# Mixture-of-experts stage of a vision-transformer kernel: blocks of 128 rows of one expert against steps of two units of 64 rows of two experts

## The chip, the cores and the metric

The kernel runs on one NeuronCore of a Trainium2 chip, in float32. The metric is the device time of one launch in microseconds, lower is better.

## The reference

An image tower: patches are embedded, one retention block (attention without softmax) and its gated MLP follow, then a mixture of experts. There are 64 sequences of 37 tokens, 2368 tokens of 256 numbers. The part around the change is the last one:

```python
topk_w, topk_i = lax.top_k(masked_scores, K)            # K = 6 of E = 64 experts
topk_w = topk_w / (topk_w.sum(axis=-1, keepdims=True) + 1e-08)
comb = jnp.zeros((T, E), x.dtype).at[jnp.arange(T)[:, None], topk_i].add(topk_w)
h = jax.nn.silu(jnp.einsum('th,eih->eti', x, eg_w)) * jnp.einsum('th,eih->eti', x, eu_w)
routed = jnp.einsum('eti,ehi,te->th', h, ed_w, comb)
return (shared + routed).reshape(B, S, H)
```

Each of the 2368 x 6 = 14208 pairs of token and expert needs two products of 256 by 128 (gate and up), SiLU of the one times the other, and a product of 128 by 256 (down), weighted by the router's share.

## The kernel before, in words

The program is written out by hand for each engine; engines wait for each other on semaphores. Embedding, retention and MLP fill the first 415 us. While the router runs, GpSimd scatters every token's row (256 numbers and 18 of bookkeeping, `ROW` = 274) into `x_slots` in device memory, sorted by expert (`scatter`, L479). Then VectorE builds tables of blocks (L1386 to L1425): a block is 128 rows of one expert, and `tabs` holds for each block its expert and the place of its rows.

The 174 blocks (`NBLK`) are laid out in 6 lanes (`LANES`) of 29 (`LANE`). Lane q has one weight buffer `moe_w[q]`; consecutive blocks of a lane mostly have the same expert, and then the weights stay: the table entry carries +64, and the weight DMA is skipped by its condition. Blocks are worked through lane by lane in turn, block b in lane b mod 6. Per block:

- SP (`load_pair`, L378): for two blocks at a time it reads the table entries (L381), waits until `down` of the block six back has ended (`y_done`, L386), and issues the weight DMA (384 KB, L387), which is skipped if the expert is the same.
- ScalarE's queue (`load_rows`, L693): issues the DMA of the block's 128 rows into `xg`, a ring of `RING` = 8, eight blocks ahead (L700).
- TensorE (loop at L1042): `gate_up(b)`, then the transposes `turn_rows(b + 2)` (L1018), then `down(b - 1)`. In `gate_up` the weights are the stationary side (128 columns) and the 128 tokens move; the hidden values thus come out with the hidden index on the partitions, as `down` needs them.
- ScalarE: `gate_silu(b)` (L683), `rows_turned(b + 2)` (L677: transposed rows out of PSUM), `weighted(b - 1)` (L691: result times the router's share).
- VectorE: `product(b)` (L1432), and for two blocks at a time `extras` (L1451 to L1455), the row's weights and the places to send to.
- GpSimd: `send(b)` (L511), an indirect DMA of the 128 result rows into `y_tok`.

After that come the shared expert and the sum over the six results of each token (`shared_in`, `shared_out`, `combine`), up to the end. All matmuls go through `mm` (L731), so they share that line; the profile's tiles `W` and `bank` are all of the on-chip memory and of PSUM.

Of the kernel before, what the change touches and what calls it, by code (L numbers as in the profile page):

```python
# [23 lines left out]
F32 = mybir.dt.float32  # L24
# [38 lines left out]
assert FULL % 2 == 0 and 0 < REST <= 64 and NBLK % 2 == 0  # L63
# [33 lines left out]
def build(nc, a, out):  # L97

    with ExitStack() as ctx:
# [10 lines left out]
        y_tok = nc.dram_tensor("y_tok", (TRASH + NBLK, D), F32, kind="Internal").ap()  # L110
# [79 lines left out]
        le, lb = (carve([128, 2, NE]) for j in range(2))  # L190
        bcol = carve([128, 2])
        ecol, scol, ccol, jcol = (carve([128, 2]) for j in range(4))
# [19 lines left out]
        own = carve([128, LANE, LANES])  # L212
        inval = carve([128, LANE, LANES], I32)
        bcs = carve([128, 8, 128])
        rowf, same = (carve([1, NBLK]) for j in range(2))
        used[0] += -used[0] % 4
        tabs = carve([1, LANE, LANES, 2], I32)
# [14 lines left out]
        for name in ("weights", "posrow", "zero_rows", "setup",  # L232
# [13 lines left out]
                     "xgT_done", "xgT_ready", "gu_done", "sg_ready", "hb_ready", "y_done", "ys_ready",  # L246
# [19 lines left out]
        def bc(ap, axis, n):  # L266
# [7 lines left out]
                  (bcol[:, :], a["c_bcol"]),  # L274
# [49 lines left out]
        def _(sp):  # L324
# [65 lines left out]
            for b in range(0, NBLK, 2):  # L390
                load_pair(b)

            for b in range(YRING):
                sp.wait_ge(y_sent[b], 16 * len(range(b, NBLK, YRING)))
# [17 lines left out]
        def _(pool):  # L412
# [100 lines left out]
            for b in range(NBLK):  # L513
                send(b)
# [1030 lines left out]
```

## Time and profile before

| | us |
|---|---|
| median of 3 runs | 808.61 (807.78 to 810.40) |
| the profiled execution | 808.63 |
| its span, first to last instruction | 806.8 |

| engine | busy us | share of the span |
|---|---|---|
| TensorE, matmuls | 723.7 | 90% |
| TensorE, weight loads (beside the matmuls) | 633.6 | 79% |
| VectorE | 424.9 | 53% |
| ScalarE | 341.0 | 42% |
| GpSimd | 349.1 | 43% |

The expert stage is the stretch from the first transposes of token rows at 453.72 us to 732.24 us. Shares over the whole span mix stages; what a change of one stage is worth is read in that stage's own windows.

### The profile page before, as it was taken

To read this page: it belongs to the slowest core of one execution; us is meant where nothing else is said; L and a number is where in the kernel's file an instruction comes from. 1 tells how busy PE (TensorE), PEld (TensorE's weight loads), DVE (VectorE), ACT (ScalarE), POOL (GpSimd) and SP (SyncE) were. 2 spreads that over 40 slices of the span, in tenths; PEclk is the share of its full clock that TensorE was granted. 3 is DMA by queue.
4 is the path that set the end of the run, shared out by engine and by line. 5 is a ranking of instruction groups with operands and counts; after the bars stand their busy time and mean duration, and the time that the engine had idled before them with its cause. 6 is when DMAs were issued, how large, how long until landed. Compare 5 with 4: busy or idle time off the path is not lost. (4 is left out here: it accounts for less than half of the span.)

```text
span 806.8 us, 16639 instructions
## 1 busy us (share of the span) xinstructions
PE 723.7 (90%) x5214; PEld 633.6 (79%) x5214; DVE 424.9 (53%) x1525; ACT 341.0 (42%) x852; POOL 349.1 (43%) x415
## 2 busy tenths in 40 slices
PE   6997999999989999999941399999999999997775
PEld 4876888888768888888831399999999999996664
DVE  0325566565445677777656144444444444444886
ACT  0001544344434444454420166666666656662000
POOL 1016322121011477777777056666656566662000
PEclk9998999999989999999985599999999999999997
DMA  5889832222100122222223556677766565645883
GB/s 175 259 238 272 225 93 84 88 82 87 45 0 1 41 92 87 90 87 89 92 99 110 175 150 178 215 227 226 227 203 182 163 185 166 177 122 218 282 264 106
DMA packets 77946, 119.00 MB, mean 147 GB/s; under 512 B 13084, under 2 KB 61221, under 8 KB 77862
## 3 DMA queue, kind: packets, MB, share of 16 engines
q1 hardware_dynamic: 32816, 57.05, 23.0%
q10 hardware_dynamic: 31318, 30.68, 14.2%
q0 software_dynamic: 13728, 30.24, 10.5%
q8 instruction: 42, 0.69, 0.4%
q14 instruction: 42, 0.34, 0.2%
HBM read 126.20 MB, written 54.92 MB: 224 GB/s over the span
## 5 line engine op out<-in xcount | busy, mean ns | idle before, releaser
L731 PE MATMUL bank<-W 128*128 128x128 f32 (+13 forms) x4723 | 696.9, 324 | 40.6 <-DVE W L1469 16.5
L731 PEld LDWEIGHTS bank<-W 128*128 128x128 f32 (+8 forms) x4723 | 591.9, 175 | 124.5 <-issue 24.3
L511 POOL DMA_INDIRECT y_tok<-W x174 | 169.1, 972 | 120.2 <-issue 79.4
L488 POOL DMA_INDIRECT x_slots<-W x114 | 114.7, 1006 | 42.8 <-issue 31.8
L1432 DVE TENSOR_TENSOR W<-bank,W 128x128 f32<-128x128 f32 x174 | 50.8, 292 | 145.4 <-ACT W L683 143.4
L691 ACT ACTIVATE W<-bank,W 128x256 f32<-128x256 f32 x174 | 82.6, 475 | 91.4 <-PE bank L731 71.0
L1018 PE MATMUL bank<-W 128*128 128x128 f32 x348 | 67.5, 276 | 15.0 <-DMA W<-x_slots 15.0
L677 ACT ACTIVATE W<-bank 128x256 f32<-128x256 f32 x174 | 66.8, 385 | 32.6 <-issue 32.3
L1018 PEld LDWEIGHTS bank<-W 128*128 128x128 f32 x348 | 44.0, 142 | 15.8 <-issue 15.2
L1152 DVE TENSOR_TENSOR W<-bank,W 111x444 f32<-111x444 f32 x88 | 48.4, 612 | 12.4 <-PE bank L731 12.4
L620 ACT ACTIVATE W<-bank,W 114x256 f32<-114x256 f32 (+3 forms) x60 | 27.4, 458 | 60.3 <-PE bank L731 60.2
L466 POOL TENSOR_TENSOR W<-W 111x256 f32<-111x256 f32 x22 | 15.8, 717 | 84.0 <-DVE W L1098 84.0
L683 ACT ACTIVATE W<-bank 128x128 f32<-128x128 f32 x174 | 48.1, 276 | 5.5 <-PE bank L731 5.3
L1231 DVE SCALAR_TENSOR_TENSOR W<-bank,W 114x256 f32<-114x256 f32 (+3 forms) x60 | 26.9, 461 | 22.1 <-ACT W L620 21.9
L475 POOL TENSOR_TENSOR W<-W 128x2 f32<-128x2 f32 (+1 forms) x20 | 5.1, 254 | 74.6 <-DVE W L1203 74.5
L1088 DVE TENSOR_TENSOR W<-bank,W 111x256 f32 x22 | 9.4, 425 | 50.2 <-PE bank L731 34.4
L662 ACT ACT_TABLE_LOAD x1 | 1.3, 1283 | 73.7 <-PE bank L759 73.7
L723 ACT ACTIVATE W<-bank 128x512 f32<-128x512 f32 x10 | 6.0, 597 | 59.2 <-PE bank L731 59.2
L436 POOL TENSOR_TENSOR W<-W 111x16 f32<-111x16 f32 (+1 forms) x2 | 0.4, 216 | 59.6 <-DVE W L1090 59.6
L541 ACT ACTIVATE W<-bank,W 128x222 f32<-128x222 f32 x44 | 20.0, 536 | 11.7 <-PE bank L731 11.7
L1216 DVE TENSOR_SCALAR W<-W 128x256 f32<-128x256 f32 (+1 forms) x38 | 14.0, 410 | 16.5 <-POOL W L477 16.4
L886 PE MATMUL bank<-W 128*128 128x128 f32 (+1 forms) x76 | 12.2, 283 | 10.9 <-DVE W L1216 10.9
(152 smaller groups left out, 498.8 us busy)
## 6 DMA issues: line engine op xcount, KB each, us to landing
W<-in_moe SPq DMA_DIRECT2D x174, 384.0 KB
W<-x_slots ACTq DMA_DIRECT2D x174, 137.0 KB
W<-y_tok SPq DMA_DIRECT2D x18, 768.0 KB, 5.7
x_slots<-W SPq DMA_DIRECT2D x1, 8768.0 KB, 35.5
W<-in_patches SPq DMA_DIRECT2D x20, 333.0 KB, 6.7
y_tok<-W POOLq DMA_INDIRECT x174
x_rows<-W SPq DMA_DIRECT2D x22, 111.0 KB
h_rows<-W SPq DMA_DIRECT2D x22, 111.0 KB
```

Source lines behind the costliest of these rows:

```text
L488: pool.indirect_dma_start(x_slots, bass.IndirectOffsetOnAxis(ap=slot_i[0:n, t, k:k + 1], axis=0), x[0:n, t, :], None, bounds_check=NE * CA ...
L511: pool.indirect_dma_start(y_tok, bass.IndirectOffsetOnAxis(ap=idx_y[:, b // 2 % EXTRA, b % 2:b % 2 + 1], axis=0), ys[b % YRING], None, bou ...
L541: ins = act.activation(qm[p % 2][:, k, i, :], b[:, k * 2 * TP:(k + 1) * 2 * TP], ACT.Identity, bias=bqm[:, k, i:i + 1], scale=odd[:, i:i + 1])
L620: act.activation(su[j % 2][0:m, 0:c], bank[j % 3][0:m, 0:c], ACT.Silu, bias=col("b_u", j, m)).then_inc(S["su_ready"], 1)
L677: act.activation(xgT[b % 2].rearrange("p a b -> p (a b)"), bank[b % 2][:, 0:256], ACT.Copy).then_inc(S["xgT_ready"], 1)
L683: act.activation(sg[b % 2], bank[2 + b % 2][:, 0:128], ACT.Silu).then_inc(S["sg_ready"], 1)
L691: act.activation(ys[b % YRING], bank[6 + b % 2][:, 0:D], ACT.Copy, scale=dw[:, b // 2 % EXTRA, b % 2, 1:2]).then_inc(S["ys_ready"], 1)
L731: return pe.matmul(out_, lhsT, rhs, start=start, stop=stop)
L1018: ins = pe.transpose(bank[b % 2][:, k * 128:(k + 1) * 128], xg[:, b % RING, k * 128:(k + 1) * 128], ident)
L1152: dve.tensor_tensor(ss[u][:, r, :, :], bank[r][0:TP, 0:4 * TP].rearrange("p (a b) -> p a b", a=4), decay[:, r, :, :], ALU.mult).then_inc(S ...
L1231: dve.scalar_tensor_tensor(hT[0:m, j, 0:c], bank[j % 3][0:m, 256:256 + c], col("b_g", j, m), su[j % 2][0:m, 0:c], ALU.add, ALU.mult).then_ ...
L1432: dve.tensor_tensor(sg[b % 2], bank[2 + b % 2][:, 128:256], sg[b % 2], ALU.mult).then_inc(S["hb_ready"], 1)
```

## The change

Experts' rows are cut into units of 64 (`UNIT`), 288 of them (`NUNIT`) in 8 lanes of 36. A step takes the current units of two neighbouring lanes, 2t and 2t+1 (`TURN` = 4 pairs of lanes, 144 steps, `NSTEP`). In `gate_up` and `down` the tokens are now the stationary side, 64 columns for each unit: unit 0 writes PSUM partitions 0 to 63, unit 1 writes 64 to 127, and the weights move, 256 columns at a time. Hidden values now come out with tokens on the partitions, so a transpose (`turn_hidden`, TensorE) and a copy out of PSUM (`hidden_turned`, VectorE) are added ahead of `down`, and `down` and `weighted` are put off by one more step. The rows of a step are loaded by two DMAs of 64 rows: SP issues the first half (`load_first`), ScalarE the second (`load_second`). SP's weight loads wait for the `down` four steps back. The tables get three columns of 128 units in place of two, and nine transposes in place of eight.

```diff
-LANES = 6
+LANES = 8
+UNIT = 64
 NREAL = SEQS * SEQ
-NBLK = (NREAL * TOPK + NE * 127) // 128
-LANE = -(-NBLK // LANES)
-NBLK = LANE * LANES
+NUNIT = -(-(NREAL * TOPK + NE * (UNIT - 1)) // UNIT)
+LANE = -(-NUNIT // LANES)
+NUNIT = LANE * LANES
+TURN = LANES // 2
+NSTEP = LANE * TURN
...
-            def load_pair(b):
-
-                i, q = divmod(b, LANES)
-                _, at = nc.values_load_multi_w_load_instructions(
-                    tabs[0:1, i, q:q + 2, :].rearrange("p q c -> p (q c)"), engines=[mybir.EngineType.SP], min_val=0, max_val=NE * CAP,
-                    skip_runtime_bounds_check_because="the table is clamped to the experts and to the rows of the slots")
-                for u in range(2):
-                    if i > 0:
-                        sp.wait_ge(S["y_done"], b + u - LANES + 1)
-                    sp.dma_start(moe_w[q + u], a["moe"][bass.ds(at[2 * u] % NE, 1), :, :].rearrange("a p n -> p (a n)"),
-                                 cond=(at[2 * u] < NE) if i > 0 else None).then_inc(w_loaded[q + u], 16)
+            def entry(s):
+
+                i, t = divmod(s, TURN)
+                return nc.values_load_multi_w_load_instructions(
+                    tabs[0:1, i, t, :], engines=[mybir.EngineType.SP], min_val=0, max_val=NE * CAP,
+                    skip_runtime_bounds_check_because="the table is clamped to the experts and to the rows of the slots")[1]
+
+            def load_weights(s, at):
+
+                t = s % TURN
+                if s >= TURN:
+                    sp.wait_ge(S["y_done"], s - TURN + 1)
+                for w in range(2):
+                    sp.dma_start(moe_w[2 * t + w], a["moe"][bass.ds(at[2 * w] & (NE - 1), 1), :, :].rearrange("a p n -> p (a n)"),
+                                 cond=(at[2 * w] < NE) if s >= TURN else None).then_inc(w_loaded[2 * t + w], 16)
+
+            def load_first(s, at):
+
+                if s >= RING:
+                    sp.wait_ge(S["xgT_done"], s - RING + 1)
+                    sp.wait_ge(S["extras_ready"], (s - RING) // 2 + 1)
+                sp.dma_start(xg[0:UNIT, s % RING, :], x_slots[bass.ds(at[1], UNIT), :]).then_inc(x_loaded[s % RING], 16)
             sp.wait_ge(S["tabs_ready"], 1)
-            for b in range(0, NBLK, 2):
-                load_pair(b)
+            for s in range(TURN):
+                load_weights(s, entry(s))
+            sp.wait_ge(S["rows_scattered"], 16 * TOPK * NW)
+            sp.wait_ge(S["zero_rows"], 32)
+            for s in range(TURN):
+                load_first(s, entry(s))
+            for s in range(TURN, NSTEP):
+                at = entry(s)
+                load_first(s, at)
+                load_weights(s, at)
...
-                    act.wait_ge(S["y_done"], b - 1)
+                    act.wait_ge(S["hbT_done"], b - 1)
...
+            def load_second(b):
+
+                i, t = divmod(b, TURN)
+                at = nc.values_load(tabs[0:1, i, t, 3:4], engines=[mybir.EngineType.Activation], min_val=0, max_val=NE * CAP,
                                     skip_runtime_bounds_check_because="the table is clamped to the rows of the slots")
                 if b >= RING:
                     act.wait_ge(S["extras_ready"], (b - RING) // 2 + 1)
-                act.dma_start(xg[:, b % RING, :], x_slots[bass.ds(at, 128), :]).then_inc(x_loaded[b % RING], 16)
+                act.dma_start(xg[UNIT:128, b % RING, :], x_slots[bass.ds(at, UNIT), :]).then_inc(x_loaded[b % RING], 16)
...
-                if b >= 1:
-                    weighted(b - 1)
+                if b >= 2:
+                    weighted(b - 2)
...
+            def halves(b):
+
+                return [(w, moe_w[2 * (b % TURN) + w]) for w in range(2)]
+
             def gate_up(b):
-                i, q = divmod(b, LANES)
-                pe.wait_ge(w_loaded[q], 16 * (i + 1))
+                for w in range(2):
+                    pe.wait_ge(w_loaded[2 * (b % TURN) + w], 16 * (b // TURN + 1))
                 pe.wait_ge(S["xgT_ready"], b + 1)
                 if b >= 2:
                     pe.wait_ge(S["hb_ready"], b - 1)
-                for s in range(2):
-                    for k in range(2):
-                        at = k * 256 + s * 128
-                        ins = mm(bank[2 + b % 2][:, s * 128:(s + 1) * 128], moe_w[q][:, at:at + 128], xgT[b % 2][:, k, :], k == 0, k == 1)
+                for k in range(2):
+                    for w, weight in halves(b):
+                        ins = mm(bank[2 + b % 2][w * UNIT:(w + 1) * UNIT, 0:256], xgT[b % 2][:, k, w * UNIT:(w + 1) * UNIT],
+                                 weight[:, k * 256:(k + 1) * 256], k == 0, k == 1)
                 ins.then_inc(S["gu_done"], 1)
 
-            def down(b):
+            def turn_hidden(b):
                 pe.wait_ge(S["hb_ready"], b + 1)
                 if b >= 2:
+                    pe.wait_ge(S["hbT_ready"], b - 1)
+                pe.transpose(bank[4 + b % 2][:, 0:128], sg[b % 2], ident).then_inc(S["hbT_done"], 1)
+
+            def down(b):
+                pe.wait_ge(S["hbT_ready"], b + 1)
+                if b >= 2:
                     pe.wait_ge(S["ys_ready"], b - 1)
-                mm(bank[6 + b % 2][:, 0:256], sg[b % 2], moe_w[b % LANES][:, 512:768], True, True).then_inc(S["y_done"], 1)
+                for w, weight in halves(b):
+                    ins = mm(bank[6 + b % 2][w * UNIT:(w + 1) * UNIT, 0:256], hT2[b % 2][:, w * UNIT:(w + 1) * UNIT],
+                             weight[:, 512:768], True, True)
+                ins.then_inc(S["y_done"], 1)
 
             pe.wait_ge(S["own_ready"], 1)
             turn_rows(0)
             turn_rows(1)
-            for b in range(NBLK + 1):
-                if b < NBLK:
+            for b in range(NSTEP + 2):
+                if b < NSTEP:
                     gate_up(b)
-                if b + 2 < NBLK:
+                if b + 2 < NSTEP:
                     turn_rows(b + 2)
-                if b >= 1:
-                    down(b - 1)
-
-
-            pe.wait_ge(S["ys_ready"], NBLK)
+                if 1 <= b <= NSTEP:
+                    turn_hidden(b - 1)
+                if b >= 2:
+                    down(b - 2)
...
+                dve.scalar_tensor_tensor(tabs[:, :, :, 2 * w], by_step(same, w), float(NE), by_step(rowf, w), ALU.mult, ALU.add)
+                ins = dve.tensor_copy(tabs[:, :, :, 2 * w + 1], by_step(j_row[0:1, :], w))
+            ins.then_inc(S["tabs_ready"], 1)
...
+            def hidden_turned(b):
+                dve.wait_ge(S["hbT_done"], b + 1)
+                if b >= 2:
+                    dve.wait_ge(S["y_done"], b - 1)
+                dve.tensor_copy(hT2[b % 2], bank[4 + b % 2][:, 0:128]).then_inc(S["hbT_ready"], 1)
...
-            for b in range(NBLK):
-                product(b)
-                if b % 2 == 0 and b + 2 < NBLK:
+            for b in range(NSTEP + 1):
+                if b >= 1:
+                    hidden_turned(b - 1)
+                if b < NSTEP:
+                    product(b)
+                if b % 2 == 0 and b + 2 < NSTEP:
                     extras(b // 2 + 1)
```

How SP's program reads: the names are those of the lines in the code, `W<-in_moe` is a weight load, `W<-x_slots` a load of token rows, `TENSOR_LOAD` reads the table, and `y_done` counts the ends of `down`. SP in the middle of the expert stage before, two pairs of blocks:

```order
L387 ISA [waits y_done]
L387 DMA W<-in_moe 128x768
L387 ISA [waits y_done]
L387 DMA W<-in_moe 128x768
L381 TENSOR_LOAD W
L387 ISA [waits y_done]
L387 DMA W<-in_moe 128x768
L387 ISA [waits y_done]
```

and SP in the changed kernel, from one load of token rows to just past the next:

```order
L406 DMA W<-x_slots 64x274
L398 REGISTER_ALU [waits y_done]
L398 ISA
L398 DMA W<-in_moe 128x768
L398 REGISTER_ALU
L398 ISA
L398 DMA W<-in_moe 128x768
L388 TENSOR_LOAD W
L406 ISA
L406 DMA W<-x_slots 64x274
L398 REGISTER_ALU [waits y_done]
```

The wait for `y_done` and both weight loads of a step now stand between the row loads of two consecutive steps; before, no row load was in SP's program.

TensorE in the expert stage before, a step from one `gate_up` to the next (four matmuls, two transposes, `down`):

```order
L731 MATMUL bank<-W 128x128 [waits hb_ready,xgT_ready,w_loaded3]
L731 MATMUL bank<-W 128x128 x3
L1018 MATMUL bank<-W 128x128 [waits xgT_ready,x_loaded3]
L1018 MATMUL bank<-W 128x128
L731 MATMUL bank<-W 128x256 [waits ys_ready,hb_ready]
```

and in the changed kernel:

```order
L758 MATMUL bank<-W 64x256 [waits xgT_ready,hb_ready,w_loaded3,w_loaded2]
L758 MATMUL bank<-W 64x256 x3
L1045 MATMUL bank<-W 128x128 [waits xgT_ready,x_loaded7]
L1045 MATMUL bank<-W 128x128
L1068 MATMUL bank<-W 128x128 [waits hbT_ready,hb_ready]
L758 MATMUL bank<-W 64x256 [waits ys_ready,hbT_ready]
L758 MATMUL bank<-W 64x256
```

The transposes of token rows, which wait for `x_loaded`, now stand ahead of one more transpose and of `down`, whose end is what `y_done` counts.

## Rows read from the trace of the kernel before

**Rows 1.** Windows: busy us (x instructions) of PE, PEld, DVE, ACT, POOL; clock; DMA share; GB/s.

```profile
460.00:730.00 270.00, 268.52 (x2072) 258.54 (x2071) 117.36 (x603) 174.33 (x517) 165.86 (x171) 0.99 0.61 182
```

**Rows 2.** Timeline of the expert stage: start us, duration us, engine, line, what.

```profile
453.72 0.66 PE L1018 MATMUL bank<-W 128*128 128x128 f32 x2 [14.86 <-DMA W<-x_slots]
...
464.30 0.38 PE L1018 MATMUL bank<-W 128*128 128x128 f32 x2
...
487.44 0.38 PE L1018 MATMUL bank<-W 128*128 128x128 f32 x2
487.67 1.49 PE L731 MATMUL bank<-W 128*128 128x256 f32 x10
488.99 0.38 PE L1018 MATMUL bank<-W 128*128 128x128 f32 x2
...
487.07 0.35 SPq L387 DMA_DIRECT2D W<-in_moe  x1
...
488.62 0.07 SPq L387 DMA_DIRECT2D W<-in_moe  x1
...
451.43 2.81 ACTq L700 DMA_DIRECT2D W<-x_slots  x4
...
600.62 0.34 ACTq L700 DMA_DIRECT2D W<-x_slots  x1
...
732.24 0.95 PEld L731 LDWEIGHTS bank<-W 128*128 128x128 f32 x5 [0.97 <-ACT W L691]
```

**Rows 3.** The chain that ended last, matmuls of the shared expert, 24 passes.

```profile
744.97 5.47 PE bank L731 x24
```

**Rows 4.** Waits from 455 to 735 us: us in total, times, longest.

```profile
PEld bank L731 <- DMA W<-in_moe: 0.2, 1, 0.2
...
PE bank L1018 <- DMA W<-x_slots: 0.2, 1, 0.2
```

**Rows 5.** Timeline of TensorE's weight loads in the retention stage, 128 to 131.3 us.

```profile
128.76 0.73 PEld L731 LDWEIGHTS bank<-W 111*32 111x32 f32 x32 [0.29 <-issue]
129.66 1.43 PEld L731 LDWEIGHTS bank<-W 128*128 128x128 f32 x8 [0.17 <-issue]
```

**Rows 6.** SP's lines L387 and L381, 460 to 700 us: duration ns min/median/max.

```profile
L387 SPq FUSED_REGOPS  x152: 227/228/241, 463.5 to 698.8; - x152
L387 SPq DMA_DIRECT2D W<-in_moe x152: 73/73/348, 463.9 to 699.1; - x152
...
L381 SPq TENSOR_LOAD <-W x76: 293/299/611, 465.6 to 699.2; - x76
```

**Rows 7.** ScalarE's queue, line L700, 460 to 700 us, the same columns.

```profile
L700 ACTq FUSED_REGOPS  x153: 37/37/37, 460.9 to 698.7; - x153
L700 ACTq MOVE W<-x_slots x153: 29/29/29, 460.9 to 698.7; - x153
```

**Rows 8.** DMA: median us to landing; ScalarE's queue from 601.4 to 602.5 us.

```profile
W<-x_rows SPq DMA_DIRECT2D x18, 128.0 KB, 2.1
...
q10 hardware_dynamic: 144, 0.14, 47.7%
```

**Rows 9.** Windows around changes of the clock, columns as in rows 1.

```profile
791.00:798.00 7.00, 4.36 (x27) 3.57 (x26) 5.61 (x13) 1.20 (x2) 0.00 (x0) 1.00 0.43 111
798.00:806.00 8.00, 1.97 (x4) 0.75 (x4) 4.23 (x9) 0.00 (x0) 0.00 (x0) 0.50 0.08 26
...
228.00:231.40 3.40, 3.14 (x8) 2.37 (x9) 0.00 (x0) 1.62 (x3) 0.00 (x0) 0.50 0.00 0
231.40:235.00 3.60, 3.60 (x20) 2.84 (x19) 0.86 (x2) 2.33 (x5) 0.00 (x0) 1.00 0.00 0
```

**Rows 10.** Groups of TensorE from 416 to 463 us, at half clock: busy us, mean ns.

```profile
L1018 PE MATMUL bank<-W 128*128 128x128 f32 x8 | 2.6, 430 | 15.0 <-DMA W<-x_slots 15.0
...
L731 PE MATMUL bank<-W 128*128 128x256 f32 x2 | 1.1, 634 | 0.0
```

**Rows 11.** SP's DMA queue: packets, MB, share; 488.25 to 490.15, then 455 to 735.

```profile
q1 hardware_dynamic: 144, 0.39, 66.8%
...
q1 hardware_dynamic: 4032, 11.01, 12.0%
```

More of the change, by code:

```diff
@@ L62 @@
 FAR = 1 << 20
-assert FULL % 2 == 0 and 0 < REST <= 64 and NBLK % 2 == 0
+assert FULL % 2 == 0 and 0 < REST <= 64 and NSTEP % 2 == 0 and 2 * UNIT == 128 and NUNIT <= 3 * 128
 FRING = 4
@@ L189, in build @@
         nbi = carve([128, NE], I32)
-        le, lb = (carve([128, 2, NE]) for j in range(2))
-        bcol = carve([128, 2])
-        ecol, scol, ccol, jcol = (carve([128, 2]) for j in range(4))
+        le, lb = (carve([128, 3, NE]) for j in range(2))
+        bcol = carve([128, 3])
+        in_unit = carve([128, 2])
+        trow = carve([1, LANE, TURN])
+        ecol, scol, ccol, jcol = (carve([128, 3]) for j in range(4))
         xn = [xn_pair[:, u, :] for u in range(2)]
@@ L211, in build @@
         ys = [carve([128, D]) for p in range(YRING)]
[L212 to L215, printed above, removed]
+        hT2 = [carve([128, 128]) for p in range(2)]
+        own = carve([128, LANE, TURN])
+        inval = carve([128, LANE, TURN], I32)
+        bcs = carve([128, 9, 128])
+        rowf, same = (carve([1, NUNIT]) for j in range(2))
+        padf = carve([1, LANE, TURN])
         used[0] += -used[0] % 4
-        tabs = carve([1, LANE, LANES, 2], I32)
+        tabs = carve([1, LANE, TURN, 4], I32)
         dw = carve([128, EXTRA, 2, 2])
@@ L511, in send @@
                 pool.indirect_dma_start(y_tok, bass.IndirectOffsetOnAxis(ap=idx_y[:, b // 2 % EXTRA, b % 2:b % 2 + 1], axis=0),
-                                        ys[b % YRING], None, bounds_check=TRASH + NBLK - 1, oob_is_err=False).then_inc(y_sent[b % YRING], 16)
-            for b in range(NBLK):
+                                        ys[b % YRING], None, bounds_check=TRASH + NSTEP - 1, oob_is_err=False).then_inc(y_sent[b % YRING], 16)
+            for b in range(NSTEP):
                 send(b)
@@ L1007, in _ @@
             pe.wait_ge(S["tables_bc"], 1)
-            for j in range(8):
-                ins = pe.transpose(bank[6 + j // 4][:, j % 4 * 128:j % 4 * 128 + 128], bcs[:, j, :], ident)
+            for j in range(9):
+                ins = pe.transpose(bank[4 + j // 3][:, j % 3 * 128:j % 3 * 128 + 128], bcs[:, j, :], ident)
             ins.then_inc(S["bc_turned"], 1)
             def turn_rows(b):
-                pe.wait_ge(x_loaded[b % RING], 16 * (b // RING + 1))
+                pe.wait_ge(x_loaded[b % RING], 32 * (b // RING + 1))
                 if b >= 2:
@@ new lines, in _ @@
+            e_row, j_row, c_row = (bank[4 + k][:, 0:NUNIT] for k in range(3))
+            do(dve.tensor_copy(rowf, e_row[0:1, :]))
+            do(dve.tensor_tensor(same[:, 1:NUNIT], rowf[:, 1:NUNIT], rowf[:, 0:NUNIT - 1], ALU.is_equal))
+            do(dve.memset(same[:, 0::LANE], 0.0))
+            for w in range(2):
+                dve.scalar_tensor_tensor(tabs[:, :, :, 2 * w], by_step(same, w), float(NE), by_step(rowf, w), ALU.mult, ALU.add)
+                ins = dve.tensor_copy(tabs[:, :, :, 2 * w + 1], by_step(j_row[0:1, :], w))
@@ new lines, in _ @@
+            ins.then_inc(S["tabs_ready"], 1)
+            for w in range(2):
+                mine = slice(w * UNIT, (w + 1) * UNIT)
+                dve.tensor_copy(own[mine, :, :], by_step(e_row[mine, :], w))
+                do(dve.tensor_scalar(inval[mine, :, :], by_step(c_row[mine, :], w), in_unit[mine, 0:1], float(INVALID), ALU.is_gt, ALU.mult))
+            do(dve.tensor_scalar(padf, by_step(c_row[0:1, :], 0), 0.0, None, ALU.is_gt))
+            dve.scalar_tensor_tensor(inval[0:1, :, :], trow, float(TRASH), padf, ALU.add, ALU.mult).then_inc(S["own_ready"], 1)
@@ L1458, in _ @@
             extras(0)
-            for b in range(NBLK):
-                product(b)
-                if b % 2 == 0 and b + 2 < NBLK:
+            for b in range(NSTEP + 1):
+                if b >= 1:
+                    hidden_turned(b - 1)
+                if b < NSTEP:
+                    product(b)
+                if b % 2 == 0 and b + 2 < NSTEP:
                     extras(b // 2 + 1)
```

62 lines of the change are left out of this document (27 added, 35 removed).

## The prediction

> **What bounds the kernel now.** The profiled execution took 808.63 us, 806.8 of them span, and agrees with the median of the runs (808.61), so the sum below is made against it. The windows by stage come first. From 460 to 730 us TensorE is busy 268.5 of 270 us at a granted clock of 0.99, while VectorE has 117, ScalarE 174 and GpSimd 166 us [rows 1]: the expert stage is bound by TensorE. The timeline then gives the step: transposes of step b+2 and the ten matmul passes that follow come round every 1.54 us (487.44 and 488.99, rounded up), and a float32 matmul is two passes [rows 2]. Twenty-four passes of 256 columns take 5.47 us, of which 0.38 is the last one's whole record, so a pass of 256 columns costs 0.221 us and, from the step, one of 128 columns 0.11; two transposes, recorded as 0.38 together where one alone is 0.27, cost 0.108 each [rows 2, 3]. Sum: 2 x 0.108 + 8 x 0.11 + 2 x 0.221 = 1.54. Last, the waits of that stage: TensorE waits 0.2 us for weights and 0.2 us for token rows in all, once it has started [rows 4]. Transfers are hidden, and what hides them is distance: rows are asked for eight steps ahead by ScalarE, weights when the `down` six blocks back has ended.
>
> **What TensorE's own work becomes.** 174 blocks become 144 steps of two units of 64 rows. A step has 2 transposes (0.22 us), a third for the hidden activations (0.11), 8 passes of `gate_up` and 4 of `down`, all 256 columns wide but only 64 wide in the array. If the two halves run side by side, 12 passes cost 6 x 0.221 = 1.33; one after the other, 2.65. Nearest row: the attention's strips of 32 columns. 32 weight loads, that is 16 matmuls of 111 columns on four strips, pass in 0.73 us [rows 5]; one after the other they would need 32 x 0.09 = 2.9. So strips run together in float32, and I take side by side, with the serial price kept for the range. Going into and out of strips costs something: the load of 128 columns behind them comes after 0.17 us of idleness and can't hide [rows 5]; I take 0.2 us a change (bounds 0 and 0.3), two changes a step. TensorE alone: 0.33 + 1.33 + 0.4 = 2.05 us (1.65 without changes of mode, 3.4 serial), against 268.5 / 144 = 1.86 where nothing would be won. So even TensorE alone is likelier to lose 25 us than to win.
>
> **What SP gets to do decides.** SP now issues the first half of each step's rows, and in program order: rows of s, then a wait for `down(s-4)`, weights of s, rows of s+1. Rows of s+1 thus stand behind a wait for `down(s-4)`, which TensorE runs at the end of its iteration s-2, and `turn_rows(s+1)` needs them in iteration s-1, after `gate_up(s-1)` alone. The ring of eight is of no use to this half: 0.88 us of cover. Behind the late `turn_rows(s+1)` on TensorE stand `turn_hidden(s-2)` and `down(s-3)`, and the end of `down(s-3)` is what lets SP go on. It is a closed loop, once a step:
> - End of `down` to SP: 0.03 (the two passes of `down` from 487.67 end at 488.27, and the skipped weight DMA is at 488.62 with 0.26 of register work ahead of it) [rows 2, 6].
> - Two weight entries, mostly skipped: before, each is 0.228 + 0.029 + 0.073 us and gaps, 0.40 [rows 6]; now the remainder by 64 is an AND, and ScalarE's register step without a remainder takes 0.037 [rows 7]. 2 x 0.3 = 0.6 (0.42 to 0.8).
> - Table entry of the next step: 0.30 and a gap, 0.33 [rows 6]. Address and move: 0.13 [rows 6, 7].
> - Issue to landing of 64 rows: no row shows it. 128 rows took 2.3 us at the stage's start (451.43 to 453.72), 128 KB of x_rows 2.1 [rows 2, 8]. In the steady state 128 rows issued at 600.62 are moved by 602.5, under 1.9 us, with, I estimate, about 0.8 of traffic [rows 2, 8]; half of them would be 1.4. I take 1.7 (1.4 to 2.3), nearest the steady row.
> - TensorE until the next `down` ends, at full clock: wake 0.05, exposed load 0.11, three transposes 0.32, change 0.2, second slot of `down` 0.22, its record 0.38: 1.28 (1.0 without the change, 1.7 with `down` serial).
>
> Sum 2.8 + 1.28 = 4.1 us a step. TensorE is then busy about 2.2 of 4.1 us, which puts its clock in question. When it was busy 4.36 of 7.00 us (791 to 798) the granted clock went from 1.00 to 0.50 (2.4 to 1.2 GHz); it rose again after 3.14 busy of 3.40 at 0.50 [rows 9]. At 1.2 GHz the records are 0.43 and 0.63 us long [rows 10], TensorE's part of the loop becomes 0.05 + 0.2 + 3 x 0.22 + 0.3 + 0.43 + 0.63 = 2.3, and the step 5.1, with TensorE busy some 3.7 of it. Neither level looks stable to me, so I take the middle, 4.6 us a step.
>
> Over the 175 steps of rows 1 ScalarE is busy 1.0 us a step, VectorE 0.67 and GpSimd 0.95; VectorE gets one copy of 128 x 128 more, ScalarE nothing, so all stay beside a step of 4 us [rows 1]. Sending fewer, equally large blocks back is free for the same reason.
>
> **Weights.** Run on the given inputs, the reference's router fills 29 experts. Laid out in 6 lanes of 29 blocks that makes 34 loads, 28 after the first six, and the trace has 4032 packets in the stage, at 144 a load just those 28 [rows 11]. In 8 lanes of 36 units it makes 35: 8 at the start and 27 in 26 of the steps. Such a load moves for 1.9 us [rows 11] and takes 0.35 to issue instead of 0.07 [rows 2]; weights of s have the whole of iteration s-1 to land, 4.6 us against 3.4 from the `down` to the last packet, so TensorE doesn't wait for them. But the rows of s+1 follow them in the same queue: issue 0.27 and some 0.65 of queueing, 26 x 0.9 = 24 us (7 for the issue alone, 57 with the whole transfer).
>
> **Start and end.** The first token rows are asked for at 451.43, when the six first loads have moved [rows 2]; two more of at most 1.9 us are +3 us, the wider tables on VectorE and TensorE +2. The first three steps stay at 10.6 us (453.72 to 464.30) [rows 2]; of the 146 iterations (two drain) 139 lie in the loop and the last four take 2.05 each, 8 us.
>
> **Sum.** Outside the stage (before 453.72 and after TensorE's next work at 732.24 [rows 2]): 808.6 - 278.5 = 530.1. Then 530.1 + 5 + 10.6 + 139 x 4.6 (639.4) + 24 + 8 = 1217 us. I forecast **1215 us**.
>
> **Rivals.**
> - *The loop, at one clock.* 4.1 a step all through gives 1148, 5.1 gives 1287. Same mechanism; within the forecast, chance 0.82 in all.
> - *The loop with the halves not side by side.* For it: no row has two strips of 64 columns. Against: [rows 5]. `down` is two slots longer in the loop, +0.44 at full, +0.86 at half clock, 139 x 0.6 = 83: 1300. Chance 0.05.
> - *Passes in strict order.* If the second pass of a matmul must start before the first pass of the other half's, one slot more per `down` lies in the loop, 139 x 0.3 = 42: 1259. [rows 5] speak against it: in that order at most two strips could run together and the 32 loads would need some 1.6 us, not 0.73. Chance 0.05. By the Trainium skill (TensorE: Matmul & The Clock Gate, "The mechanism" in the part on packing small matmuls) matmuls start and end strictly in program order; by that rule this rival would be the outcome, and the trace's 0.73 us doesn't bear it out for a float32 matmul of two passes.
> - *No loop, slower.* Should SP's rows come early enough after all, TensorE has 143 x 2.05 = 293 us and waits for weights: 3.6 us from `down` to landing against 1.85 of one iteration, 1.75 each in some 20 of the 26 steps, 35 us. 530 + 5 + 10.6 + 293 + 35 = 874. Chance 0.05: nothing but a misreading of the order would make it so.
> - *Faster.* No loop, no wait for weights, free changes of mode: 143 x 1.65 = 236, so 782. It decides at `down` to rows landed under 0.9 us; the shortest I can put together is 2.3. Chance 0.03.
>
> **Numbers.** Low end: all at full clock, landing 1.5, loads nearly free: 3.85 a step, 1104. High end: half clock, landing 2.0: 5.4 a step, 1329. I give 1110 to 1325; what is left out is the two cases without a loop and the tails. Within 0.3%, which is about what a measurement of this kernel can tell from no change, would take a coincidence of the last two: 0.01. Faster 0.03, slower 0.96.
>
> **What would show it.** Right: TensorE busy about half of the stage; its idle time in front of `turn_rows` (the transposes of token rows), put down to the DMA of x_slots, some 2 us in nearly every step; SP waiting for `down` every time; a step of 4 to 5 us, longer by about 1 us after a weight load; clock between 0.5 and 1. Passes on the two halves starting in pairs. Wrong: transposes that follow `gate_up` at once, steps of 2 us, or waits of TensorE for weights; a step above 5.5 would mean that a term of the loop is missing.

## The result, and the profile after

The changed kernel takes **1326.93 us** (median of 4 runs, 1323.89 to 1330.86) where the kernel before takes 808.33 in the same job (4 runs): 1.6415 times as long, 95% interval 1.6378 to 1.6452. The forecast was 1215, its range ended at 1325, so the time lies 2 us above the range. The profiled execution is the slowest of the four, 1330.86 us, 1329.0 of them span.

The page of the changed kernel: busy times, the 40 slices of TensorE's work and of its granted clock, and the chain of waits by engine and by line. L758 is the matmul, L1045 `turn_rows`, L1068 `turn_hidden`; SP issues weights in L398, reads the table in L388 and issues rows in L406.

```profile
PE 919.7 (69%) x5287; PEld 600.5 (45%) x5287; DVE 436.5 (33%) x1571; ACT 328.1 (25%) x762; POOL 320.1 (24%) x385
...
PE   7989998999996345556545565555556655555676
...
PEclk9989998999996566776576766665666666766888
...
DMA 25%; PE 22%; SPq 11%; issue 8%; DVE 1%; ACT 0%; POOL 0%; POOLq 0%; ACTq 0%
DMA W<-x_slots 25%; PE bank L758 14%; SPq L398 7%; PE bank L1045 6%; SPq L388 3%; PE bank L1068 2%; SPq L406 1%; DVE W L1528 0%; DVE W L1536 0%; ACT W L750 0%; DMA W<-y_tok 0%; DMA y_tok<-W 0%; SPq L405 0%; DVE W L1538 0%; DVE W L1539 0%
...
L1045 PE MATMUL bank<-W 128*128 128x128 f32 x288 | 83.5, 384 | 347.6 <-DMA W<-x_slots 347.6
...
W<-x_slots SPq DMA_DIRECT2D x144, 68.5 KB, 2.2
W<-x_slots ACTq DMA_DIRECT2D x144, 68.5 KB, 2.2
```

The first 12 slices show TensorE busy 70 to 90% and more, at a clock of 0.8 and above; from then on it is half busy at 0.5 to 0.7, up to the last three slices, which lie for the most part behind the expert stage. The chain reads like the loop of the prediction: a row transfer from x_slots, TensorE, SP's weight issue, SP's table entry, SP's row issue, and again the transfer. TensorE has waited 347.6 us for token rows in front of `turn_rows`.

The windows of the expert stage, columns as in [rows 1], and the waits of the same stretch:

```profile
460.00:1240.00 780.00, 450.65 (x2106) 216.42 (x2104) 123.67 (x631) 158.83 (x422) 134.52 (x139) 0.65 0.20 57
```

```profile
PEld bank L1045 <- DMA W<-x_slots: 434.8, 138, 5.0
...
PE bank L1045 <- DMA W<-x_slots: 329.2, 138, 4.4
```

and, over the whole span, what SP waits for ahead of its weight issues:

```profile
SPq L398 <- PE bank L758: 506.0, 140, 10.1
```

TensorE is busy 58% of 780 us, where it was busy 268.5 of 270 [rows 1], at a clock of 0.65 instead of 0.99; the 0.2 us of waiting for rows [rows 4] have become 329, in 138 of the 139 steps, and SP waits for `down` in every one of them. Nothing waits for weights.

One step by the timelines of TensorE, of its weight loads and of SP, 799 to 806.5 us, columns as in [rows 2]:

```profile
800.05 0.69 PE L1045 MATMUL bank<-W 128*128 128x128 f32 x2 [2.47 <-DMA W<-x_slots]
800.53 0.42 PE L1068 MATMUL bank<-W 128*128 128x128 f32 x1
800.88 2.83 PE L758 MATMUL bank<-W 128*64 128x256 f32 x12
805.75 0.69 PE L1045 MATMUL bank<-W 128*128 128x128 f32 x2 [2.03 <-DMA W<-x_slots]
```

```profile
800.88 0.30 PEld L758 LDWEIGHTS bank<-W 128*64 128x64 f32 x4 [0.33 <-issue]
801.37 0.24 PEld L758 LDWEIGHTS bank<-W 128*64 128x64 f32 x2 [0.19 <-issue]
801.80 0.24 PEld L758 LDWEIGHTS bank<-W 128*64 128x64 f32 x2 [0.19 <-issue]
```

```profile
802.40 0.54 SPq L398 DMA_DIRECT2D W<-in_moe  x2
803.50 0.49 SPq L406 DMA_DIRECT2D W<-x_slots  x1
```

The passes of the two halves start in pairs. The clock is at half here (a transpose pair is 0.69 long, at full clock 0.44). `down` is over at about 802.0 (its last pair starts at 801.37 and a pass of 256 columns at half clock is 0.63 long [rows 10]); SP is then released, issues two skipped weight DMAs, reads the entry and issues the rows at 803.50; TensorE turns them at 805.75. So: TensorE 1.97, SP 1.48, transfer 2.25, together 5.70 us.

What SP does in the step (lines L398, L388 and L406, 460 to 1240 us; duration in ns as minimum, median, maximum, then first and last start):

```profile
L398 SPq ALU_OP  x278: 32/33/43, 464.5 to 1239.1; - x139
L398 SPq FUSED_REGOPS  x278: 174/174/194, 464.6 to 1239.2; - x139
L398 SPq MOVE W<-in_moe x278: 29/29/38, 464.8 to 1239.4; - x139
L398 SPq DMA_DIRECT2D W<-in_moe x278: 73/82/357, 465.2 to 1239.5; - x139
```

```profile
L388 SPq TENSOR_LOAD <-W x139: 293/298/307, 465.8 to 1239.6; - x139
```

```profile
L406 SPq FUSED_REGOPS  x139: 37/42/42, 466.2 to 1240.0; - x139
L406 SPq MOVE W<-x_slots x138: 29/29/29, 466.2 to 1234.1; - x138
L406 SPq DMA_DIRECT2D W<-x_slots x138: 474/479/515, 466.3 to 1234.1; - x138
```

From the first to the last row issue are 137 steps in 767.8 us: 5.60 us a step. By the starts of TensorE's transposes, the 26 steps that hold a weight load take 6.43 us on average, the others 5.41 (median 5.61); the shortest of these take 4.7 to 4.8, at full clock.

### The profile page after: what moved, and what is told of

Read it like the earlier page. It is cut to its first block, busy times and chain, and to the rows that moved or that the text cites. A ratio compares the mean times of both kernels' runs of the same rounds, so it can differ in the third digit from the quotient of the medians.

```text
span 1329.0 us, 18067 instructions
## 1 busy us (share of the span) xinstructions
PE 919.7 (69%) x5287; PEld 600.5 (45%) x5287; DVE 436.5 (33%) x1571; ACT 328.1 (25%) x762; POOL 320.1 (24%) x385
## 3 DMA queue, kind: packets, MB, share of 16 engines
q1 hardware_dynamic: 44480, 67.55, 17.1%
## 4 chain that ended last, share of the span: by engine, by line
DMA 25%; PE 22%; SPq 11%; issue 8%; DVE 1%; ACT 0%; POOL 0%; POOLq 0%; ACTq 0%
DMA W<-x_slots 25%; PE bank L758 14%; SPq L398 7%; PE bank L1045 6%; SPq L388 3%; PE bank L1068 2%; SPq L406 1%; DVE W L1528 0%; DVE W L1536 0%; ACT W L750 0%; DMA W<-y_tok 0%; DMA y_tok<-W 0%; SPq L405 0%; DVE W L1538 0%; DVE W L1539 0%
## 5 line engine op out<-in xcount | busy, mean ns | idle before, releaser
L758 PE MATMUL bank<-W 128*64 128x256 f32 (+13 forms) x4711 | 806.3, 431 | 36.5 <-DVE W L1528 17.6
L758 PEld LDWEIGHTS bank<-W 128*64 128x64 f32 (+9 forms) x4711 | 523.5, 179 | 240.2 <-issue 138.4
L1045 PE MATMUL bank<-W 128*128 128x128 f32 x288 | 83.5, 384 | 347.6 <-DMA W<-x_slots 347.6
L537 POOL DMA_INDIRECT y_tok<-W x144 | 139.9, 971 | 667.9 <-ACT W L717 650.3
L1045 PEld LDWEIGHTS bank<-W 128*128 128x128 f32 x288 | 36.0, 176 | 456.2 <-DMA W<-x_slots 438.4
L1488 DVE COPY W<-bank 128x128 f32<-128x128 f32 x144 | 42.0, 292 | 348.5 <-PE bank L1068 348.5
L703 ACT ACTIVATE W<-bank 128x256 f32<-128x256 f32 x144 | 55.1, 383 | 404.7 <-PE bank L1045 404.5
L1507 DVE TENSOR_TENSOR W<-W 128x12 f32<-128x12 f32 x72 | 12.4, 172 | 316.6 <-issue 281.8
L717 ACT ACTIVATE W<-bank,W 128x256 f32<-128x256 f32 x144 | 68.2, 474 | 115.3 <-PE bank L758 115.3
L1068 PE MATMUL bank<-W 128*128 128x128 f32 x144 | 51.8, 360 | 0.0
L1482 DVE TENSOR_TENSOR W<-bank,W 128x128 f32<-128x128 f32 x144 | 40.4, 281 | 2.6 <-ACT W L709 2.5
L1068 PEld LDWEIGHTS bank<-W 128*128 128x128 f32 x144 | 27.4, 190 | 1.6 <-issue 1.1
## 6 DMA issues: line engine op xcount, KB each, us to landing
W<-x_slots SPq DMA_DIRECT2D x144, 68.5 KB, 2.2
W<-x_slots ACTq DMA_DIRECT2D x144, 68.5 KB, 2.2
```

Source lines behind the costliest of these rows:

```text
L537: pool.indirect_dma_start(y_tok, bass.IndirectOffsetOnAxis(ap=idx_y[:, b // 2 % EXTRA, b % 2:b % 2 + 1], axis=0), ys[b % YRING], None, bou ...
L703: act.activation(xgT[b % 2].rearrange("p a b -> p (a b)"), bank[b % 2][:, 0:256], ACT.Copy).then_inc(S["xgT_ready"], 1)
L717: act.activation(ys[b % YRING], bank[6 + b % 2][:, 0:D], ACT.Copy, scale=dw[:, b // 2 % EXTRA, b % 2, 1:2]).then_inc(S["ys_ready"], 1)
L758: return pe.matmul(out_, lhsT, rhs, start=start, stop=stop)
L1045: ins = pe.transpose(bank[b % 2][:, k * 128:(k + 1) * 128], xg[:, b % RING, k * 128:(k + 1) * 128], ident)
L1068: pe.transpose(bank[4 + b % 2][:, 0:128], sg[b % 2], ident).then_inc(S["hbT_done"], 1)
```

## The experiments

Two theories stood at the start. **The loop:** time is lost because SP issues the rows of s+1 behind its wait for `down(s-4)`. **TensorE itself:** the time goes into what the change does to TensorE (halves that do not overlap, changes of mode, lower clock from shorter work), and the wait for rows is a sign of it. Each run is compared with the kernel before in the same job (808.62, 808.89 and 807.85 us).

**e1_rows_ahead.** SP asks for rows four steps earlier in its program; everything else is as in the changed kernel.

```diff
-            for s in range(TURN):
+            AHEAD = 4
+            for s in range(TURN + AHEAD):
                 load_first(s, entry(s))
             for s in range(TURN, NSTEP):
-                at = entry(s)
-                load_first(s, at)
-                load_weights(s, at)
+                load_weights(s, entry(s))
+                if s + AHEAD < NSTEP:
+                    load_first(s + AHEAD, entry(s + AHEAD))
```

> The changed kernel, with SP asking for the rows of step s+4 right behind the weights of step s, so that no row load needed soon stands behind the wait for a down. Loop theory: the wait of TensorE for token rows is gone, the step is TensorE's own, 2.05 us at full clock, plus waits for weights in some 20 steps of 1.75 us: about 874 us (850 to 900). Rival, that the column halves and changes of mode themselves make the step long: it stays above 1200 us. In between, 950 to 1100, would mean that the weights or another wait take over.

938.78 us, 1.1625 times before (1.1578 to 1.1673): 388 us of the loss of 519 are gone, and no wait for x_slots is left. It stayed above the 850 to 900 expected, since two other things now bound it, in the windows of the stage and in its waits:

```profile
460.00:850.00 390.00, 314.69 (x2091) 161.18 (x2091) 123.06 (x629) 156.64 (x418) 133.14 (x137) 0.91 0.40 113
```

```profile
PEld bank L759 <- DMA W<-in_moe: 61.8, 60, 4.7
```

and in the timeline of the same kernel:

```profile
601.64 0.54 SPq L398 DMA_DIRECT2D W<-in_moe  x2
...
602.22 0.66 PEld L759 LDWEIGHTS bank<-W 128*64 128x64 f32 x8 [0.67 <-DMA W<-in_moe]
...
602.75 0.49 SPq L406 DMA_DIRECT2D W<-x_slots  x1
...
603.97 0.53 SPq L398 DMA_DIRECT2D W<-in_moe  x2
```

Even without a wait, SP needs 2.33 us a step (weight issues at 601.64 and 603.97) for two table reads, two weight entries and the row issue, more than TensorE's 1.93 (e5, below); the step is then SP's. And at real weight loads TensorE waits up to 4.7 us, because a lane's new weights are asked for when the `down` four steps back has ended, and that leaves about one step before they are needed.

**e7_before_sp_near and e8_before_sp_far.** The cross-check: the kernel *before*, with none of the new matmuls. SP issues 64 rows of each block in program order (entry, rows of b, wait for `down(b-BACK)`, weights of b), ScalarE the other 64. The two differ in one number, BACK, 3 in e7 and 6 in e8.

```diff
+BACK = 3
...
+            def load_weights(b, at):
+                q = b % LANES
+                if b >= LANES:
+                    sp.wait_ge(S["y_done"], b - BACK + 1)
...
+                sp.dma_start(xg[0:64, b % RING, :], x_slots[bass.ds(at[1], 64), :]).then_inc(x_loaded[b % RING], 16)
...
+            for b in range(LANES, NBLK):
+                at = entry(b)
+                load_first(b, at)
+                load_weights(b, at)
...
-                act.dma_start(xg[:, b % RING, :], x_slots[bass.ds(at, 128), :]).then_inc(x_loaded[b % RING], 16)
+                act.dma_start(xg[64:128, b % RING, :], x_slots[bass.ds(at + 64, 64), :]).then_inc(x_loaded[b % RING], 16)
```

> The kernel before with the loop alone: SP issues 64 of each block's 128 rows in program order with the weights, and waits for the down of three blocks back, as near as the changed kernel's wait. TensorE's work is the old one. Loop theory: a step of 0.03 + 0.45 + 0.33 + 0.13 + 2.2 for the landing + 1.0 on TensorE = 4.1 us at full clock, 4.9 at half: 808 + 174 x (4.1 to 4.9 - 1.54) = 1250 to 1395 us. Rival, that it takes the new TensorE work: near 808 us.

> As the run before, but SP waits for the down of six blocks back, as the kernel before does. Everything else (two row DMAs of 64, SP's order) is the same. Loop theory: four steps of distance, 6 us, cover the 3.1 us of entries and landing, so within 1% of 808 us. Rival, that splitting the row loads or SP's work for each block costs by itself: 830 us and more.

With the wait three back: 1359.29 us, 1.6789 times before (1.6726 to 1.6851). With the wait six back: 854.35 us, 1.0566 (1.0528 to 1.0604). The stage of the first, windows and waits:

```profile
460.00:1270.00 810.00, 445.51 (x2011) 382.15 (x2009) 113.72 (x587) 185.44 (x503) 163.21 (x168) 0.70 0.22 60
```

```profile
PEld bank L1045 <- DMA W<-x_slots: 407.2, 165, 4.8
```

and of the second:

```profile
460.00:765.00 305.00, 274.69 (x2011) 254.83 (x2011) 116.77 (x585) 160.09 (x501) 161.52 (x166) 0.99 0.56 160
```

```profile
PEld bank L1045 <- DMA W<-x_slots: 38.6, 47, 3.4
```

with SP's wait for `down` and its row issues in the same stretch (columns as in [rows 6]):

```profile
SPq L400 <- PE bank L758: 6.7, 3, 5.0
...
L407 SPq DMA_DIRECT2D W<-x_slots x165: 456/480/1085, 463.2 to 764.2; - x165
```

The same 2011 matmuls of the same shapes: in the one TensorE waits at nearly every block, at a clock of 0.70, in the other 47 times. Distance alone is worth 505 us, with no units, no halves and no change of mode. The theory of TensorE itself can't give that. The expectation for e8, within 1% of before, failed: the 46 us that it lost are what its rival named, 830 us and more. The trace says where they go. SP waits for `down` only three times, 6.7 us in all, and otherwise goes from one instruction to the next; still its row issues are (764.2 - 463.2) / 164 = 1.84 us apart on average, and never less than 1.68, beside TensorE's 1.54. SP has a row DMA more for each block, and a table read for every block instead of every second one. So SP's own program sets the pace of e8, 0.3 us a block slower than TensorE, some 50 us over 166 blocks by this estimate. The Trainium skill (DMA: Bandwidth & Descriptors, "Rules for kernel authors") advises against splitting a transfer over disjoint partition halves, since both halves share the same DMA engines. By that rule the split alone brings nothing; e8 was no faster with it, but as SP bounds it, no run here tests the rule.

**e5_weights_kept.** e1 with the condition of the weight DMA never true after the first load of a lane.

```diff
-                             cond=(at[2 * w] < NE) if s >= TURN else None
+                             cond=(at[2 * w] < 0) if s >= TURN else None
```

> Rows ahead, and no weights are loaded after the first eight (the condition never holds; experts are computed with the wrong weights, all else is the same). Weights theory: the waits for weights (62 us with a name and the half clock after them) go, steps lie between 1.93 and SP's 2.32: 820 to 880 us. Rival, that SP or mode changes alone make 939: no change.

816.91 us (9 runs, 814.02 to 820.26), 1.0095 times before (1.0069 to 1.0122), just under the expected range. In the stage TensorE never stops:

```profile
460.00:730.00 270.00, 270.00 (x2083) 150.77 (x2080) 129.34 (x626) 147.49 (x416) 132.17 (x136) 0.99 0.43 124
```

```profile
601.01 0.44 PE L1046 MATMUL bank<-W 128*128 128x128 f32 x2
601.29 0.27 PE L1069 MATMUL bank<-W 128*128 128x128 f32 x1
601.49 1.52 PE L759 MATMUL bank<-W 128*64 128x256 f32 x12
602.94 0.44 PE L1046 MATMUL bank<-W 128*128 128x128 f32 x2
```

This is the step of TensorE alone: 602.94 - 601.01 = 1.93 us. Twelve passes side by side are 6 x 0.221 = 1.33, three transposes 0.32; what is left, 0.28, I put down to the two changes of mode (between transposes on the whole array and passes on its halves), 0.14 us each. That is a subtraction, and it fits the starts: from the third transpose to the first pass on the halves it is 0.20 us (601.29 to 601.49), where a transpose costs 0.108. The Trainium skill (TensorEngine Tiling (Array Packing), "Key Properties") says that a change of the tiling mode drains TensorE. The trace agrees in so far as time is lost there; whether by draining or by the first weight load behind the change, it does not tell. The edit did more than intended: it also removed register work from SP's entries, so this run doesn't price the weight loads alone.

**e4_one_half.** e1 with both units in column half 0, one unit after the other, the second unit's sums in columns 256 to 511 of the same bank; so the second unit's results are not its own. Four matmuls ahead of the stage fill the banks.

```diff
-                        ins = mm(bank[2 + b % 2][w * UNIT:(w + 1) * UNIT, 0:256], xgT[b % 2][:, k, w * UNIT:(w + 1) * UNIT],
+                        ins = mm(bank[2 + b % 2][0:UNIT, w * 256:(w + 1) * 256], xgT[b % 2][:, k, w * UNIT:(w + 1) * UNIT],
...
-                    ins = mm(bank[6 + b % 2][w * UNIT:(w + 1) * UNIT, 0:256], hT2[b % 2][:, w * UNIT:(w + 1) * UNIT],
+                    ins = mm(bank[6 + b % 2][0:UNIT, w * 256:(w + 1) * 256], hT2[b % 2][:, w * UNIT:(w + 1) * UNIT],
```

> Rows ahead, but both units of a step use the same column half of the array, one after the other (the second unit's sums go to other columns of the bank; what is read out of the upper partitions is then not that unit's). If the halves do run side by side, as the strips of the retention stage do, this adds 6 x 0.221 = 1.33 us to TensorE's step of 1.93: 545 + 143 x 3.26 = 1011 and some 10 for weights, about 1020 us. If they never overlapped, nothing changes: 939 us. If only half of the passes pair, about 1000.

1022.33 us, 1.2639 (1.2585 to 1.2692), as expected; the stage:

```profile
460.00:930.00 470.00, 454.08 (x2089) 257.81 (x2089) 122.38 (x629) 157.86 (x418) 133.13 (x137) 1.00 0.33 94
```

Its undisturbed step is 3.22 us against 1.93, 1.29 more where six more slots make 6 x 0.221 = 1.33. The two halves run fully side by side in float32, two passes and all. Had the passes run in strict order, as one rival of the prediction has it, the twelve passes of a step would have taken seven slots on two halves, and one half would have added five, 1.1 us, and not 1.29.

**e2_filler.** The changed kernel with eight passes of 128 x 128 by 256 (four matmuls) more in each step, behind `gate_up`.

```diff
                 ins.then_inc(S["gu_done"], 1)
+                for _ in range(4):
+                    mm(bank[b % 2][:, 256:512], ident, sgu[:, 0, 0, :], True, True)
```

> The changed kernel with four more full-width matmuls (8 passes, 1.8 us at full clock) in each step between gate_up and the transposes of token rows, where TensorE waits anyway; their result is not used. Clock theory: TensorE stays at full clock, its part of the loop shrinks, the step falls from 5.54 to about 4.8 us, the time by some 105 us to about 1220, with more work done. Rival, that the low clock lies off the loop or that the filler stands in its way: 1327 us or more.

1268.62 us, 1.5708 (1.5652 to 1.5764): 58 us *less* than the changed kernel, though it does more. The theory asked for 105; the direction holds, the size doesn't. TensorE, and the stage:

```profile
800.07 0.44 PE L1045 MATMUL bank<-W 128*128 128x128 f32 x2 [0.95 <-DMA W<-x_slots]
...
800.54 3.44 PE L758 MATMUL bank<-W 128*64 128x256 f32 x20
804.87 0.44 PE L1045 MATMUL bank<-W 128*128 128x128 f32 x2 [0.89 <-DMA W<-x_slots]
```

```profile
460.00:1170.00 710.00, 556.40 (x3205) 355.44 (x3205) 122.30 (x624) 157.16 (x417) 133.48 (x137) 0.98 0.22 63
```

The clock is 0.98 instead of 0.65 and the step without a load 4.90 us on average instead of 5.41. So the loop at full clock is some 4.8 us, not 4.1: what separates it from the forecast is not the clock. Steps with a load take 6.01, 1.1 more.

**e6_sixteen_rows.** The changed kernel with SP fetching only 16 rows, ScalarE's queue the other 48 of the first unit.

```diff
-                sp.dma_start(xg[0:UNIT, s % RING, :], x_slots[bass.ds(at[1], UNIT), :])
+                sp.dma_start(xg[0:16, s % RING, :], x_slots[bass.ds(at[1], 16), :])
...
+                act.dma_start(xg[16:UNIT, b % RING, :], x_slots[bass.ds(at[1] + 16, UNIT - 16), :]).then_inc(x_loaded[b % RING], 16)
```

> The changed kernel, but SP's row load holds 16 of the unit's 64 rows; ScalarE's queue loads the other 48 well ahead. The loop is left as it is. If the landing of 2.24 us is latency and not transfer, as I now think, it falls by at most 0.3 us: 139 x 0.3 = 42, so 1285 to 1327 us. If it goes with the size, it falls by over 1 us: under 1190 us.

1244.39 us, 1.5388 (1.5296 to 1.5479), 83 us less than the changed kernel, between the sizes of the two theories. The page's landing times of its row DMAs:

```profile
W<-x_slots ACTq DMA_DIRECT2D x144, 68.5 KB, 2.2
...
W<-x_slots ACTq DMA_DIRECT2D x144, 51.4 KB, 1.8
...
W<-x_slots SPq DMA_DIRECT2D x144, 17.1 KB, 1.7
```

A quarter of the bytes lands 0.5 us sooner and no more: at 17.1 KB 1.7 us are left. The times count from the start of the issue, and 0.15 of the 0.5 is the issue itself, 0.33 us instead of 0.48. 0.5 x 139 = 70 us of the 83 are the landing; the rest I put down to a clock of 0.73 in the stage instead of 0.65. The Trainium skill (DMA: Bandwidth & Descriptors, "Anatomy of one DMA") gives a fixed cost of about 2.0 us for GpSimd's path, most of it for the confirmation at the end; here, through SP's and ScalarE's queues, the rows make it at most 1.7.

**e3_twelve_lanes.** e1 with twelve lanes, so that SP's wait is for the `down` six steps back, which gives weights three steps before they are needed instead of one; rows are asked for two steps ahead, so that the first six steps and two more fill the ring of eight.

```diff
-LANES = 8
+LANES = 12
...
-            AHEAD = 4
+            AHEAD = 2
```

> Rows asked for ahead (by two steps here, the ring holds eight) and twelve lanes of 24 units instead of eight of 36: a lane's weights may be loaded three steps before they are needed instead of one. Weights theory: what the run with rows ahead still waits for is the weights, and behind them SP, whose two table reads, two weight entries and one row issue make 2.3 us a step. Then TensorE's waits for weights go, and 143 x (1.93 to 2.32) + 545 = 820 to 880 us. Rival, that something else fills the gap: it stays at 939.

894.43 us, 1.1067 (1.1013 to 1.112), missing the 820 to 880. The waits for weights went, as meant, and waits for rows came back:

```profile
PEld bank L1046 <- DMA W<-x_slots: 71.9, 91, 2.6
...
PEld bank L759 <- DMA W<-in_moe: 5.5, 5, 1.9
```

SP's wait for `down` in the same stretch:

```profile
SPq L398 <- PE bank L759: 10.1, 1, 10.1
```

SP waits for `down` once; all other time it works, and its row issues are 2.48 us apart on average, never less than 2.3, beside TensorE's 1.93. It is SP's own program that makes rows late here; asking for them further ahead would not make it shorter.

**e9_ahead_kept.** All repairs together, shown against the changed kernel: twelve lanes, a ring of twelve, rows four steps ahead, and each table entry read once and kept.

```diff
-LANES = 8
+LANES = 12
...
-RING, YRING, EXTRA = 8, 4, 6
+RING, YRING, EXTRA = 12, 4, 6
...
-            for s in range(TURN):
-                load_first(s, entry(s))
+            AHEAD = 4
+            kept = {}
+            for s in range(TURN + AHEAD):
+                kept[s] = entry(s) if s >= TURN else None
+                load_first(s, kept[s] or entry(s))
             for s in range(TURN, NSTEP):
-                at = entry(s)
-                load_first(s, at)
-                load_weights(s, at)
+                load_weights(s, kept.pop(s))
+                if s + AHEAD < NSTEP:
+                    kept[s + AHEAD] = entry(s + AHEAD)
+                    load_first(s + AHEAD, kept[s + AHEAD])
```

> Everything that the runs so far point to: twelve lanes, rows asked for four steps ahead (a ring of twelve), and each table entry read once, so that SP has 2.0 us of work a step in place of 2.3. If waits for weights, for rows and for SP are all that lies above TensorE's own 1.93 us a step, 545 + 143 x (1.93 to 2.05) = 821 to 838 us, still slower than before. Rival, that transfers of weights keep colliding with rows: 860 us and more.

848.0 us, 1.0496 (1.0461 to 1.0531), between what was expected and the rival. TensorE in its stage:

```profile
465.00:760.00 295.00, 277.65 (x2095) 152.47 (x2097) 126.17 (x631) 152.71 (x420) 132.94 (x137) 0.98 0.52 149
```

Most steps are at 1.93 us, the mean is 2.11; SP's program is down to 1.97 us a step (row issues at 601.69, 603.66 and 605.64). What is left is 17 us of idleness in the stage, most of it in some 17 long steps that follow weight loads, and a stage that begins at 463.7 us instead of 456.0, with twelve first loads in front of it. Why these steps are long stays open. No version beat the kernel before, and TensorE alone says why: 144 x 1.93 = 278 us against 174 x 1.54 = 268.

## Why the direction held and the size missed

**Direction, mechanism and place held.** e7 against e8 shows that a row issue behind a near wait costs 505 us by itself; e1 shows that 388 of this kernel's 519 us go when SP's order is changed and nothing of TensorE's work. The things foretold in the trace are there: TensorE busy about half of the stage (58%), some 2 us idle in front of `turn_rows` at nearly every step, SP waiting for `down` each time, a clock between 0.5 and 1 (0.65), passes in pairs, 35 weight loads. Longer steps after a load, expected at 0.9 more, were 1.0 more (6.43 against 5.41). The stage began at 456.0, 2.3 us later than before and not 5.

**The step that failed is the size of the loop,** "Sum 2.8 + 1.28 = 4.1 us a step" at full clock and 5.1 at half. By the sum, 139 steps at 4.6 and 24 us of loads make 4.77 a step; measured are 5.60. Over 139 steps the difference is 115 us, which is what the profiled time is above the sum (1330.9 - 1217 = 114). Term by term, at half clock:

- *Issue to landing, taken at 1.7:* 2.25 measured, +0.55. The rows of whole transfers (2.3 and 2.1 [rows 2, 8]) were the right ones; the estimate that halved the bytes of a steady transfer was too short, as e6 shows: a quarter of the rows still needs 1.7 us, the figure taken for all 64.
- *Two weight entries, taken at 0.6:* 0.94, outside their bounds of 0.42 to 0.8. I had argued that a remainder by 64 costs one AND and priced the register step by ScalarE's 37 ns [rows 7]. It is 174 ns, beside an ALU step of 33. The fused step of L398 serves the address and the condition; that of SP's own row issue (L406), with an address and no condition, takes 42, so ScalarE's line was no measure for it. Which of its parts takes the rest no run separates. SP's part in all is 1.48 instead of 1.09.
- *TensorE's part at half clock, taken at 2.3:* 1.97, -0.3. From the third transpose to the first pass on the halves it is 0.35 us, 0.13 more than a transpose, where 0.3 was taken for the change; the exposed weight load, taken at 0.2, shows as 0.05 (0.48 for the first two transposes against 2 x 0.215).

Together +0.6 at half clock, and at full clock 4.8 against 4.1, so +0.65 in the middle: 90 of the 115 us. **The second size is the clock.** "I take the middle" of the two levels; the mean step without a load, 5.41, lies 70% of the way from 4.8 to 5.7, and 70% of the time at 0.5 is also what a mean clock of 0.65 says. The missing 20% of 0.9 us, over 139 steps, are 25 us. The two make the 115.

**The rivals.** The loop with serial halves and the one with passes in strict order would have given 1300 and 1259, nearer to the measured time than the forecast; e4 and the pairs in the timeline show that neither is what happened. A time near a rival's is no evidence for it. The loop at half clock throughout (1287) was the nearest case with the mechanism that did happen, and half clock is what the kernel has 70% of the time; but its price for that loop, 5.1, was short as well, against 5.7. For the cases without a loop, TensorE's own work was put at 2.05 us a step; e5 measures 1.93. The 874 us of the case without a loop lie between e9 (848) and e1 (939), the versions that take the loop out.

**The range** was too narrow at the top because its high end took a landing of 2.0 at half clock, with the weight entries at their middle, although [rows 2] had shown 2.3 and the bounds of both terms stood in the text. With both at their upper bounds, half clock gives 5.1 + 0.6 + 0.2 = 5.9 a step. The high end that was worked out, 1329, was stated as 1325; the kernel's 1327 lies between the two, but it comes from a longer landing and longer entries at a clock that is not always at half, so a hit by that would have been luck. The test "a step above 5.5 would mean that a term of the loop is missing" was set too tightly for the same reason: the step is 5.60 with its loads and 5.70 at half clock, and none was missing.

## What to carry to other kernels

Ask of each DMA issue which wait stands ahead of it in its engine's program, and how many iterations lie between the work that releases that wait and the work that needs the data; a ring of buffers gives no cover if the issue stands behind a near wait. When that makes a closed loop, price it as a latency times the number of steps, each term by the nearest whole measurement and not by a share of it, and read the price of a conditional DMA's register work from a row that has a condition. Count also the issuing engine's own program per step: where SP no longer waited for `down`, in most steps of e1, in e3 and in e8, it was slower than TensorE (2.33 and 2.48 us against 1.93, 1.84 against 1.54) and set the pace. And before repairing the loop, compare the bare engine times: here 278 against 268 us, so that even the best repair of SP's order could only come near to the kernel before.

## What the runs showed of the hardware

- A transfer of 64 rows (68.5 KB) took 0.48 us to issue, on SP's and on ScalarE's queue; 128 rows took 0.34 in the kernel before [rows 2], and 16 rows 0.33 in e6. Why the middle size is dearest stays open; no run here tells.
- More work made the kernel faster: with eight matmul passes more per step the clock in the stage was 0.98 instead of 0.65, and the time fell by 58 us.
- Float32 matmuls in the two column halves overlapped completely, twelve passes in the time of six, at about 0.14 us for each change between whole array and halves (by subtraction, in e5).
- Two skipped weight DMAs cost SP 0.94 us a step in the changed kernel, though they moved nothing: the register step ahead of each took 174 ns, where the row issue's, without a condition, took 42.
